# Sparse graph attention: value chunks in ring positions of their own, a per-class split of weighted slots, and an earlier tail

**Profile.** How to read it: one execution, slowest core, us unless ns; L and a number is a source line. 1 busy time by engine, 2 the same in 40 slices (tenths; PEclk the granted TensorE clock), 3 DMA queues, 4 the chain that set the end, 5 groups by cost and what they waited for, 6 DMA issues and landing times. The chain is left out here.

```text
span 618.0 us, 6151 instructions
## 1 busy us (share of the span) xinstructions
PE 480.8 (78%) x1440; PEld 241.7 (39%) x1440; DVE 456.5 (74%) x1546; ACT 385.5 (62%) x564; POOL 326.3 (53%) x366
## 2 busy tenths in 40 slices
PE   0199996156879998899899988897699992849970
PEld 0046442022444554444444444443355540424530
DVE  6657688509994999799939988998676559787730
ACT  4987998579958799887579988832143431204110
POOL 1000014377655876755478687555787773683110
PEclk9997998768889999888799988888599997669996
DMA  8899999899976799997857999456177853774000
GB/s 338 309 378 393 367 384 386 272 336 385 368 276 245 247 333 367 400 408 280 337 178 254 387 370 414 163 186 190 46 243 237 285 198 102 209 233 137 34 34 20
DMA packets 42343, 165.77 MB, mean 268 GB/s; under 512 B 12710, under 2 KB 13222, under 8 KB 38208
## 3 DMA queue, kind: packets, MB, share of 16 engines
q0 software_dynamic: 35008, 93.77, 44.1%
q1 hardware_dynamic: 7296, 71.57, 29.6%
HBM read 185.10 MB, written 8.67 MB: 314 GB/s over the span
## 5 line engine op out<-in xcount | busy, mean ns | idle before, releaser
L507 POOL DMA_INDIRECT ring<-in_kv,sorted_record x184 | 190.1, 1033 | 110.3 <-issue 49.9
L984 PE MATMUL bank<-w_out,ctxT 128*128 128x512 f32 x256 | 143.3, 711 | 18.2 <-ACT ctxT L633 18.2
L600 ACT ACTIVATE words<-mask,one_bias 128x4096 uint8<-128x4096 f32 x32 | 118.4, 3699 | 13.0 <-DMA mask<-in_adj 12.8
L960 PE MATMUL bank<-w_scores,hT 128*128 128x512 f32 x256 | 122.0, 621 | 5.2 <-ACT hT L628 5.2
L758 DVE CUSTOM_DVE_ANT_0 product<-ring,q_t 128x512 f32<-128x512 f32 x184 | 116.7, 694 | 1.0
L607 ACT ACTIVATE sign_junk<-mask 128x4096 uint8<-128x4096 uint32 x32 | 115.2, 3601 | 0.0
L984 PEld LDWEIGHTS bank<-w_out,ctxT 128*128 128x128 f32 x256 | 55.4, 228 | 80.9 <-issue 62.7
L997 PE MATMUL bank<-ring,diag 128*128 128x512 f32 x166 | 77.8, 601 | 3.8 <-ACT diag L654 3.8
L960 PEld LDWEIGHTS bank<-w_scores,hT 128*128 128x128 f32 x256 | 49.0, 198 | 71.6 <-issue 54.5
L628 ACT COPY hT<-bank 128x512 f32<-128x512 f32 x32 | 18.5, 580 | 76.8 <-PE bank L951 76.8
L686 DVE MAX8 cand<-words 128x8 uint32<-128x256 uint32 x128 | 44.9, 413 | 29.2 <-ACT words L600 28.9
(11 more groups left out here) (123 smaller groups left out, 629.0 us busy)
## 6 DMA issues: line engine op xcount, KB each, us to landing
mask<-in_adj SPq DMA_DIRECT2D x32, 2048.0 KB, 9.9
ring<-in_kv POOLq DMA_DIRECT2D x8, 1024.0 KB, 9.9
ring<-in_kv,sorted_record POOLq DMA_INDIRECT x184, 5.9
ring<-in_wq SPq DMA_DIRECT2D x1, 1024.0 KB, 12.9
ring<-in_wk SPq DMA_DIRECT2D x1, 1024.0 KB, 10.0
ring<-in_wv SPq DMA_DIRECT2D x1, 1024.0 KB, 11.3
ring<-in_wmT SPq DMA_DIRECT2D x1, 1024.0 KB, 14.1
records<-record,place POOLq DMA_INDIRECT x32
```

The costliest lines, as they stand in the source:

```text
L507: nc.gpsimd.indirect_dma_start(out=ring[:, position, :], out_offset=None, in_=kv, in_offset=bass.IndirectOffsetOnAxis(ap=sorted_record[:, ...
L600: nc.scalar.activation(words[t % 2][:, :].bitcast(U8), mask[t % 2][:, :], ACT.Relu, scale=EXACT, bias=one_bias[:, :], accum_out=ones_sum[: ...
L960: nc.tensor.matmul(p_proj[j % 2][:, :], hT[:, c, :], w_scores[:, c, :], start=(c == 0), stop=(c == C - 1))
L984: nc.tensor.matmul(p_out[:, :], ctxT[:, c, :], w_out[:, c, :], start=(c == 0), stop=False)
```

**Timings so far.**

| what | value |
|---|---|
| median of three runs | 620.0 us |
| the profiled execution, its own time | 619.7 us |
| its span | 618.0 us |
| TensorE matmul busy | 480.8 us (78%) |
| VectorE busy | 456.5 us (74%) |
| ScalarE busy | 385.5 us (62%) |
| GpSimd busy | 326.3 us (53%) |
| bytes moved by DMA | 165.77 MB, mean 268 GB/s |
| DMA share in 60 to 110, 110 to 150, 200 to 300, 530 to 618 us | 0.97, 0.89, 0.89, 0.33 |

**Reference program.**

```python
q = query @ Wq.T + bq
k = key @ Wk.T + bk
v = value @ Wv.T + bv
scale = q.shape[0] ** 0.5
scores = jnp.einsum('nd,md->nm', q, k) / scale
adj_scores = scores * adj_matrix
adj_scores = jnp.where(jnp.abs(adj_scores) < 1e-05, -1000000000.0, adj_scores)
prob = jax.nn.softmax(adj_scores, axis=-1)
x = jnp.einsum('nm,md->nd', prob, v)
return x @ Wm.T + bm
...
h = jnp.maximum(_layernorm(x, axis=-1), 0.0)
x = x + _L0_gnn_ref(h, ...)
```

**Change tried.** The slots that VectorE weighs are now set by a job's place in its group, for the first 18 jobs and for the last 14 each. The eight value chunks have ring positions 8 to 23 to themselves and are loaded by SyncE's queue behind adjacency tiles 5 to 12; GpSimd's loads of them are gone, and so are the zeroing of positions 8 to 15 and its wait. TensorE sums three chunks and makes the first group's ranks ahead of the second weight product. VectorE reads the two weight products later. In jobs with more than six slots, the output of the job two before and the tail of the job before are now done after the sixth dot.

```diff
@@ -33,8 +33,10 @@
 DIAGS = 12
 FIRST = 13
 AHEAD = 14
-VECTOR_SLOTS = 2
-LATE_VECTOR_SLOTS = 16
+
+
+VECTOR_SLOTS = (1, 1, 7, 2, 2, 2, 1, 1)
+LATE_VECTOR_SLOTS = (3, 6, 11, 5, 4, 2, 2, 1)
 
 
 class Job:
@@ -87,7 +89,8 @@
     KEYS = SEGMENTS * TOP * BYTES
     SCAN = 2 * SEGMENTS + 3
     assert D == W and T % GROUP == 0 and T > 2 * GROUP and CELLS <= P
-    jobs = make_jobs(T, lambda j: VECTOR_SLOTS if j + AHEAD < T else LATE_VECTOR_SLOTS)
+    EARLY = 6
+    jobs = make_jobs(T, lambda j: (VECTOR_SLOTS if j + AHEAD < T else LATE_VECTOR_SLOTS)[j % GROUP])
 
     with ExitStack() as ctx:
         def sb(name, shape, dt=F32):
@@ -181,9 +184,9 @@
 
         raw = {n: ring[:, 2 * i:2 * i + 2, :].rearrange("p s n -> p (s n)").rearrange("p (k n) -> p k n", k=C)
                for i, n in enumerate(("wq", "wk", "wv", "wmT"))}
-        BLANK, VALUES = 8, 16
-        value_chunk = [ring[:, VALUES + 2 * b:VALUES + 2 * b + 2, :].rearrange("p s n -> p (s n)")
-                       .rearrange("p (k n) -> p k n", n=D) for b in range(4)]
+        VALUES = 8
+        value_chunk = [ring[:, VALUES + 2 * i:VALUES + 2 * i + 2, :].rearrange("p s n -> p (s n)")
+                       .rearrange("p (k n) -> p k n", n=D) for i in range(J)]
         wide = [x_t[X_RING - 2], x_t[X_RING - 1]]
         bm_wide = ctx_t
         bias_hi = q_t[:, 0:D // 2].bitcast(BF16)
@@ -203,7 +206,6 @@
         values_in = [sem(f"values_in{i}") for i in range(J)]
         zeros_made = sem("zeros_made")
         consts_made = sem("consts_made")
-        ring_blanked = sem("ring_blanked")
         wide_made = sem("wide_made")
         products = sem("products")
         products_read = sem("products_read")
@@ -439,6 +441,10 @@
                     sp.wait_ge(mask_checked, t - 1)
                 sp.dma_start(mask[t % 2][:, :], adj[bass.ts(t, P), :]).then_inc(mask_in[t % 2], 16)
 
+            def load_values(i):
+                sp.dma_start(value_chunk[i], kv[i * W:(i + 1) * W, D:2 * D].rearrange("(k p) n -> p k n", p=P)
+                             ).then_inc(values_in[i], 16)
+
             def load_weight(name, src, arrived):
                 sp.dma_start(raw[name], src.rearrange("(k p) n -> p k n", p=P)).then_inc(arrived, 16)
 
@@ -456,6 +462,8 @@
             sp.dma_start(bm_wide[:, :], bm.partition_broadcast(P)).then_inc(late_weights_in, 16)
             for t in range(5, T):
                 load_mask(t)
+                if t - 5 < J:
+                    load_values(t - 5)
             for b in range(X_RING):
                 sp.wait_ge(out_stored[b], 16 * len(range(b, T, X_RING)))
             dense_sync(sp)
@@ -498,12 +506,10 @@
                         wait_once(slots_weighed, "slots_weighed", owner.first_diag + slot + 1)
                     else:
                         wait_once(tail_step, "tail_step", owner.first_tail + slot - owner.weighed + 1)
-                elif position < BLANK:
+                elif position < VALUES:
                     wait_once(products, "products", PRODUCTS - 1)
-                elif position < VALUES:
-                    wait_once(ring_blanked, "ring_blanked", 1)
                 else:
-                    wait_once(values_summed, "values_summed", J)
+                    wait_once(values_summed, "values_summed", (position - VALUES) // 2 + 1)
                 nc.gpsimd.indirect_dma_start(
                     out=ring[:, position, :], out_offset=None, in_=kv,
                     in_offset=bass.IndirectOffsetOnAxis(ap=sorted_record[:, job.tile, s:s + 1], axis=0),
@@ -550,20 +556,11 @@
                     pool.wait_ge(var_made, j + 1)
                     nc.gpsimd.tensor_tensor(rstd[:, j:j + 1], var_eps[:, j:j + 1], half[:, :], ALU.pow).then_inc(rstd_made, 1)
 
-            def load_values(i):
-                pool.wait_ge(words_made, i + 4)
-                if i >= 4:
-                    pool.wait_ge(values_summed, i - 3)
-                nc.gpsimd.dma_start(value_chunk[i % 4], kv[i * W:(i + 1) * W, D:2 * D].rearrange("(k p) n -> p k n", p=P)
-                                    ).then_inc(values_in[i], 16)
-
             def load_sorted(g):
                 pool.wait_ge(recorded, 16 * GROUP * (g + 1))
                 nc.gpsimd.dma_start(sorted_record[:, g * GROUP:(g + 1) * GROUP, :],
                                     records[g * ROWS:(g + 1) * ROWS, :].rearrange("(i p) k -> p i k", p=P)).then_inc(sorted_in, 16)
 
-            for i in range(J):
-                load_values(i)
             scatter_records(0)
             load_sorted(0)
             for j in range(3):
@@ -748,10 +745,10 @@
                 nc.vector.scalar_tensor_tensor(shift[:, own], p_shift[:, own], rstd[:, own], b_shift[:, :],
                                                ALU.mult, ALU.add).then_inc(q_made, 1)
 
-            def score_slots(j):
+            def score_slots(j, first, end):
                 job = jobs[j]
                 dve.wait_ge(q_made, 2 * j + 2)
-                for s in range(job.cap):
+                for s in range(job.cap)[first:end]:
                     dve.wait_ge(edges_in[job.at(s)], 16 * job.arrivals(s))
                     if s >= 2:
                         dve.wait_ge(dot_step, job.first_dot + s - 1)
@@ -885,7 +882,6 @@
                 dve.wait_ge(verdict_step, n + 2)
                 nc.vector.tensor_scalar(verdict[:, BAD + 1:BAD + 2], verdict[:, BAD:BAD + 1], 0.0, None, ALU.is_equal).then_inc(verdict_step, 1)
 
-            nc.vector.memset(ring[:, BLANK:VALUES, :], 0.0).then_inc(ring_blanked, 1)
             dve.wait_ge(consts_made, 1)
             dve.wait_ge(bias_in, 16 * 3)
             for i, b in enumerate((0, 2)):
@@ -895,15 +891,15 @@
             for t in range(GROUP):
                 search(t)
                 decode(t)
-                if t == 4:
-                    read_scores_weights()
             classify(0)
             read_totals(0)
             make_place(0)
-            read_out_weights()
+            read_scores_weights()
             for t in range(GROUP, FIRST):
                 search(t)
                 decode(t)
+                if t == FIRST - 2:
+                    read_out_weights()
             find_used(0)
             for j in range(T):
                 read_q(j)
@@ -912,13 +908,18 @@
                 for g in range(1, GROUPS):
                     if j == g * GROUP - 1:
                         find_used(g)
-                score_slots(j)
+                score_slots(j, 0, EARLY)
+                if jobs[j].cap > EARLY:
+                    read_out(j - 2)
+                    add_tail(j - 1)
+                    score_slots(j, EARLY, REST)
                 mask_scores(j)
                 for g in range(1, GROUPS):
                     if j == rank_step_of(g):
                         read_totals(g)
-                read_out(j - 2)
-                add_tail(j - 1)
+                if jobs[j].cap <= EARLY:
+                    read_out(j - 2)
+                    add_tail(j - 1)
                 if j == 0:
                     search(FIRST)
                     decode(FIRST)
@@ -1024,7 +1025,7 @@
             def sum_values(i):
                 pe.wait_ge(values_in[i], 16)
                 for k in range(G):
-                    last = nc.tensor.matmul(p_value_sum[:, :], ones[:, :], value_chunk[i % 4][:, k, :],
+                    last = nc.tensor.matmul(p_value_sum[:, :], ones[:, :], value_chunk[i][:, k, :],
                                             start=(i == 0 and k == 0), stop=(i == J - 1 and k == G - 1))
                 last.then_inc(values_summed, 1)
 
@@ -1042,15 +1043,15 @@
                 last = nc.tensor.matmul(p_shift[:, C:C + 1], wide[0][:, k * P:(k + 1) * P], bias_cols[:, 1, k:k + 1],
                                         start=(k == 0), stop=(k == C - 1))
             last.then_inc(products, 1)
+            for i in range(3):
+                sum_values(i)
+            sum_totals(0)
+            sum_ranks(0)
             pe.wait_ge(late_weights_in, 48)
             product_of("wv", "wmT", True)
             pe.wait_ge(products_read, C + 1)
             spread_bias(1, "wmT").then_inc(products, 1)
-            for i in range(2):
-                sum_values(i)
-            sum_totals(0)
-            sum_ranks(0)
-            for i in range(2, J):
+            for i in range(3, J):
                 sum_values(i)
             pe.wait_ge(values_summed, J)
             pe.sem_inc(products, 1)
```

**Outcome.** Change in run time: +2.5%.

The changed kernel takes 637.9 us in the median of four runs (629.6 to 639.6), against 619.7 us (618.2 to 621.0) before; the ratio is 1.025 with a 95% interval of 1.0149 to 1.0351. It is slower, and outside the range of the prediction. Medians take in all runs of a kernel; ratios compare only the runs that lie within 1.5% of the fastest of their kernel. The profiled execution took 638.4 us, with a span of 636.7 us. VectorE's busy time fell from 456.5 to 445.1 us and TensorE's rose from 480.8 to 498.8 us.

What follows compares the result with a forecast made beforehand. It took the front to be bound by GpSimd's scatter, held by value loads, and the late part by TensorE's 36.8 us of waits for VectorE's tails; 6 + 4 + 2 = 12 us less gave 608 us, range 598 to 618 us.

Steps and rivals of the forecast that it cites:

- the tail behind the sixth dot: Long jobs: tail up to ten dots (about 7 us) earlier, exponentials later by the inserted tail; counted as 2 us gain.
- The rival: VectorE stalls after the sixth dot, about 2 us in each of eight long jobs: about 624 us; slower given 0.10.
- The front part: Before the first query: value loads on SyncE's queue let the scatter start some 17 us earlier; counted as 6 us gain.
- a DMA share of 0.97: Front stretch: DMA nearly full and gathers compete with the last of the 13 masks, so 6 us was counted.
- The late tails: Late part: 15 tail slots become 11 in two jobs, 3.0 us less each on TensorE's wait; about 4 us in all.
- The wait of 14.5 us: Late part: TensorE's longest wait for a tail, put behind the job with 15 tail slots of 753 ns each.

Runs made afterwards that it cites:

- the front part alone: The changed kernel's front part, with the old split of slots and the old place of the tail: 610.7 us, ratio 0.9867 to the kernel before.

**Why the prediction was wrong.**

**The main cause.** The early tail made the kernel slow. (A job is 128 rows, and its query is the VectorE instruction that begins it. Its tail is the multiply-adds by which VectorE weighs its last slots. In the long jobs, of 7 and 16 slots, the change puts the tail of the job before behind the sixth dot, where it used to stand behind the last.) Put alone into the kernel before, it took 639.6 us against 619.0 us (ratio 1.0351, 1.0305 to 1.0396); with the early tail alone taken out of the changed kernel, the time fell from 637.9 to 610.0 us (the ratio from 1.025 to 0.9876). After the sixth dot of a 16-slot job, VectorE has to wait for the matmuls that weigh the job before: 4.90 us in job 18 (the third of the four 16-slot jobs), and 1.44 us for an output first. Its other ten dots used to run during that time. The exponentials and the copy of the totals, on which the ranking of the next rows waits, follow the last dot and come later: in job 18 the exponentials start 19.7 us behind the query and not 12.2 us. And the early tail is of no use to the others, because of the fixed orders on TensorE and ScalarE: TensorE waits for the totals before it transposes the tail, and ScalarE makes the exponentials before it copies the transposed tail. In job 18 the tail was ready at 425.2 us and was transposed at 433.6 us. With these two orders changed and the early tail kept, the kernel took 619.9 us in the median of all ten runs (0.9918 by the four fastest). The Trainium skill, "PSUM — Partial Sum Buffer", section "Engine vs sequencer instructions", says that ScalarE's and VectorE's queues are strictly first in, first out and that matmuls start in program order; the 8.4 us between the ready tail and its transpose agree with it.

**The step that failed.** The prediction counted the tail behind the sixth dot as 2 us of gain: it set the ten dots by which a tail comes earlier (about 7 us) against the time that the inserted tail takes. Its sum left out two things. What is put in between costs VectorE also the wait for its input, which is longer than the work itself (6.3 us beside 1.4 us in job 18); so measured from the query the tail there started 1.2 us earlier, not 7 (11.7 us against 12.9 us). And an earlier result is a gain only if the reader's next instruction in its own order is the one that takes it. This part alone lost some 21 us where 2 us of gain were counted. The forecast held only in the last 16-slot job: no ranking stands there, the input was ready, the tail came 7.3 us earlier behind the query, TensorE's wait for it fell from 14.52 to 8.52 us, and the next query came 2.0 us earlier (18.0 us behind the one before it, against 20.0 us).

**The rival was the right one, for half of the reason.** The prediction named VectorE's stall after the sixth dot as the strongest way to a slower kernel, at 2 us in each of eight long jobs, 16 us in all. The direction and the place were right. In three of the four 16-slot jobs VectorE waited 3.4 to 6.3 us there (in the four 7-slot jobs 0 to 3.3 us). The fourth did not lose (40.1 us over it and its successor, against 41.7 us). What the rival lacked is the other half: with TensorE's and ScalarE's orders changed, a wait of 3.43 us was still seen there in job 18, but that job and its successor took 39.1 us, against 46.2 us in the changed kernel and 37.2 us before.

**The front part was right and a little undersized.** The prediction counted 6 us for moving the value loads off GpSimd's queue. The scatter of the first records started 19.3 us earlier, the first query came 6.6 us earlier in the changed kernel, and the front part alone took 610.7 us against 619.0 us (0.9867, 0.9811 to 0.9923). The fear that a DMA share of 0.97 would take it back came true in small part at most: in the profile of the front part alone the first query was 12.9 us earlier and those from job 8 on 9.1 us, while from 110 to 150 us that kernel moved 415 GB/s against 319 GB/s before. The first query varied from 123.3 to 131.2 us between kernels with this same front part, so a gain of 6.6 us at one first query says little about the whole.

**The late tails were mis-sized, and one row was misread.** The prediction counted 4 us for 11 tail slots in place of 15 in two late jobs. TensorE's two waits behind those tails did shrink as forecast, from 8.35 to 5.29 us each. But the four slots that left VectorE are weighed by TensorE ahead of the tail, so VectorE waits for them: with the tail put back, TensorE's waits for tails from 370 us on fell by 8.0 us through the new split (37.9 to 29.9) and VectorE's waits for TensorE ahead of a tail rose by 6.1 us (9.6 to 15.7). Behind the last 16-slot job the tail started 3.3 us later (10.5 us behind the next query, not 7.2 us) and ended at the same distance; behind job 18 it ended 1.4 us nearer. The kernel with the new split measured 0.9876 and with the old one 0.9867: no gain that can be seen. The wait of 14.5 us, which the prediction put down to a tail of 15 slots, was for the six-slot tail of the job ahead of a 16-slot job, held up behind sixteen dots. The new split left it at 14.54 us; only the early tail shortened it, to 8.52 us. So the fall from 36.8 to 22.5 us in the changed kernel is the work of both parts (29.9 us with the new split and no early tail, 28.7 us with the early tail alone).

What stays open is how much of the loss falls to each of the two orders. TensorE's order alone took 631.6 us (1.0177, 1.0112 to 1.0242), which overlaps the changed kernel's interval, and ScalarE's was not tried alone. In one profiled execution of each, the four 16-slot jobs and the job behind each took 180.4 us in the changed kernel, 176.3 us with TensorE's order changed and 165.0 us with both, which points to ScalarE's as the larger share once TensorE's is changed. Open is also why, outside these eight jobs, the changed kernel lost another 8.1 us.

**What to carry to other kernels.**

Before work is moved earlier in one engine's order, look at two things in the timeline: whether its inputs are ready at the new place, and whether the engine that takes its result stands ahead of something that now comes later. A wait that falls in the table of waits is no gain by itself; if a chain has two parts in series on two engines, shifting slots between them moves the start of the second part and can leave its end in place. Before a large wait is used in a forecast, find in the timeline which instruction it stands ahead of: the 14.5 us here belonged to another tail than the one that was to be shortened. When a change has parts in different stages, time each alone: here a gain of 8 us was hidden behind a loss of 21 us.

**What the runs showed of the hardware that was not expected.**

TensorE's clock was lower in the stretch of job 18 after the change, where it had more idle time. The stretch before and after, by windows (start and end, length, busy us and instructions of TensorE's matmuls and weight loads, VectorE, ScalarE and GpSimd, granted clock, DMA share, GB/s):

```profile
403.00:419.00 16.00, 14.69 (x49) 7.64 (x48) 15.11 (x49) 4.35 (x13) 8.62 (x10) 0.93 0.62 198
```

```profile
412.00:436.00 24.00, 19.40 (x51) 10.29 (x52) 15.11 (x52) 6.37 (x20) 11.08 (x11) 0.78 0.53 163
```

The granted clock was 0.93 of the full 2.4 GHz before and 0.78 after, a mix of its two levels (1.2 and 2.4 GHz); in the latter stretch TensorE had idled 4.60 us ahead of the ranking's matmul. The product with the output weights at the end of the stretch, the same work, took 5.40 us before and 6.58 us after. That the idle time lowered the clock was not tested by itself. Nor does it make the main loss: with the early tail alone TensorE's matmuls were busy for 481.3 us in all, against 480.8 us before. In the changed kernel they were busy for 498.8 us, against 484.1 us for the same matmuls with the tail put back; why these 14.7 us came there no run shows.

Kernels with the same work also scattered unequally: 13 runs of the kernel before lie within 6.8 us, and the ten runs of the kernel with both orders changed, on the same chip, within 17 us. No run here shows why.
